# Two passes of rounded parts or one plain fp32 product in half of the array: the gate and up products of a convolution and mixture-of-experts kernel

## The chip, the cores and the metric

The kernel runs on all 8 cores of one Trainium2 chip, each core on four of the 32 images. A core has TensorE (PE; its weight loads are listed as PEld), VectorE (DVE), ScalarE (ACT), GpSimd (POOL) and SyncE (SP, which issues DMAs), each with an instruction stream of its own that is worked off in order. They meet at semaphores. The metric is the device time in microseconds of the slowest core; one execution was taken by the hardware profiler.

## What is computed

A 3x3 convolution with quantized weights and activations, then a block with group norm, a router that picks two of eight experts for each pixel, eight routed experts and a shared one, and a residual:

```python
dqx, dqw = _fake_quant(x, weight)              # x scaled by the maximum of all 32 images
x = conv(dqx, dqw) + bias
t = group_norm(x).transpose(0, 2, 3, 1).reshape(-1, C)         # tokens, C = 64
topw, topi = top_k(softmax(t @ Wg), 2);  gates = scatter(topw / topw.sum())
g = einsum('tc,eci->tei', t, w1) + b1          # gate, I = 128
u = einsum('tc,eci->tei', t, w3) + b3          # up
ye = einsum('tei,eic->tec', silu(g) * u, w2) + b2              # down
out = x + einsum('tec,te->tc', ye, gates) + shared expert of t
```

Images are 56 x 56 with 64 channels.

## The kernel before, in words

**Layout.** An image lies in SBUF as 128 partitions by 1568 columns: 64 channels of the even image rows in partitions 0 to 63, of the odd rows in 64 to 127. The two halves are called parities (`a` = 0, 1). The columns are cut into four tiles of 392 (`TN`). A token is a column of one parity, so gate and up products contract over 64 partitions only.

**Head.** All 32 images are read for the maximum (to about 88 us), the weights are quantized, images 0 and 1 are convolved (to 111.6 us).

**Steps.** Each image then takes 36 steps: steps 0 to 3 are the shared expert on the four tiles, the others the eight experts on each tile in turn. In a step TensorE makes the gate product of both parities (`up_g`) and the up product (`up_u`), ACT makes s = silu(gate) (line 859), DVE makes h = (up + bias) * s (line 1158), TensorE the down product (line 1476), the two parities in the two halves of the array's columns. In steps with k % 4 < 3, ACT and DVE take each parity by itself as soon as it is there (0.59 and 0.63 us), in the fourth both in one instruction of 784 columns. Down products come in groups of four, behind every fourth step.

**Gate and up before.** Both operands are split into a high part, rounded to the reduced format fp32r, and a low part, the rest. For parity a, the tile `toka` or `tokb` holds the high part in one half of the partitions and the low part in the other, and the stacked weights `mw[:, e, w, HIGH or LOW]` stand in both halves; two products over all 128 partitions add up in PSUM:

```python
for part in (HIGH, LOW):
    ins = pe.matmul(out[:, a, 0:TN], mw[:, expert_of(k), w, part, :], tok[par][a][:, tokens(k)],
                    start=(part == HIGH), stop=(part == LOW))
```

A matmul in fp32r is one pass over the array, one in plain fp32 (down, group mean, logits, gate rows) is two passes, and the trace lists every pass. To build the operands the kernel has `t_high` (ACT, in image 0 also GpSimd), `xn_all` or `first_apply` (the unrounded tokens, ACT or DVE), `t_low` (DVE, high subtracted from the unrounded), and for the weights line 834 (ACT) and line 623 (GpSimd).

**Slots.** PSUM has three slots of two banks for gates and ups, used in turn, and two banks `ye` for down products and small products. Gate of step k uses the slot that the up of step k-2 had, up of step k that of gate k-1. So TensorE waits, parity by parity, for h of step k-2 before gate k, and for s of step k-1 before up k:

```python
pe.wait_ge(h_done, 2 * (STEPS * p + k - 2) + a + 1)    # in up_g
pe.wait_ge(s_done, 2 * (STEPS * p + k - 1) + a + 1)    # in up_u
```

**Order.** Everything else is placed by hand at step numbers: of the next image (`AT_...`) and, in image 0, of image 0 itself and of image 1 (`FIRST_...`). The routing chain of an image is: `route` (tokens times Wg, on TensorE), copy by ACT, `logits`, copy, twelve small DVE operations `top2`, `tanh` on ACT, gates on DVE and GpSimd (`gate_values`), `gate_rows` (TensorE), copy, and a trip through DRAM that spreads the gates over the partitions (`store_gates`, `load_gates`, on SP). Before the gates of image 0 are there, its expert outputs wait in a ring of 12 buffers; from step 17 (`FIRST_MIX`) on DVE and GpSimd multiply them with the gates and add them up. In later images the outputs are mixed as they come.

Of the kernel before, what the change touches and what calls it, by code (L numbers as in the profile page):

```python
# [229 lines left out]


def tok_parts(n, tiles, a):

    return 2 * xn_parts(n, tiles) - 1 + a


def conv_moe(nc, x, wT, w13, w2, wg, cb, gns, gnb, b13, b2, group, ident, fold, rev, out):
    ctx = ExitStack()
    with ctx:
# [88 lines left out]
        h_sb = [sb(f"h_{i}", [P, 2, TN]) for i in range(H_RING - 1)]  # L328
        staged = mstage[:].rearrange("p e w i -> p (e w i)")
        h_sb.append(staged[:, 0:2 * TN].rearrange("p (a n) -> p a n", n=TN))  # L330
        ye_sb = [sb(f"yes_{i}", [P, TN]) for i in range(YE_RING - YE_STAGED)]
        ye_sb += [staged[:, (2 + i) * TN:(3 + i) * TN] for i in range(YE_STAGED)]

# [1245 lines left out]
```

## Time and profile before

| | |
|---|---|
| median of 3 runs | 476.15 us (475.1 to 476.9) |
| the profiled execution | 474.3 us, span of its slowest core 472.7 us |
| spans of the eight cores | 469.9 to 472.7 us, granted TensorE clock 0.996 to 0.999 |
| TensorE busy | 378.1 us (80%), 2096 matmul passes |
| DVE, ACT, GpSimd busy | 336.3, 246.5, 242.5 us |
| gate and up passes | 1152, 155.3 + 150.9 us busy |
| down passes | 576 |

Times in the rows are microseconds from the start of the span. The duration of a matmul pass in the trace is longer than its share of the array, since passes overlap: the distance from start to start is what counts. The trace gives neighbouring instructions of one kind as one row with their count.

### The profile page before, as it was taken

The numbers are of one execution on the slowest core, as the hardware profiler recorded it, in microseconds if no ns is written. First come the engines' busy times: TensorE is split into PE (matmuls) and PEld (weight loads), VectorE is DVE, ScalarE is ACT, GpSimd is POOL, SyncE is SP. The second block draws the span as 40 slices with busy tenths as digits, with TensorE's granted clock in tenths as the row PEclk, the third lists the DMA queues.
The fourth block names the chain that finished last, engine by engine and source line by source line (L and its number), as shares of the span: only waits on it lengthen the run. The fifth ranks groups of instructions, "written<-read, shape, count | busy, mean of one in ns | idle before, by whom it ended". The sixth has DMA issues, their size and how long they took to land.

```text
span 472.7 us, 9086 instructions; the slowest of 8 cores (469.9 to 472.7 us)
## 1 busy us (share of the span) xinstructions
PE 378.1 (80%) x2096; PEld 297.0 (63%) x2096; DVE 336.3 (71%) x505; ACT 246.5 (52%) x422; POOL 242.5 (51%) x260
## 2 busy tenths in 40 slices
PE   0000000898999899899999999999999999999994
PEld 0000000797867688588867876986887778687782
DVE  1668677847779568957878688377766877666665
ACT  0000000176698776536885665378756555566561
POOL 7001420053011489898367677524876684477673
PEclk9999999999999999999999999999999999999999
DMA  7999999750002639535706090075062306606520
GB/s 204 293 328 305 324 332 329 224 130 9 2 1 71 144 68 222 138 103 129 172 1 153 3 222 19 9 172 121 1 155 72 82 20 157 141 2 155 119 54 17
DMA packets 12849, 61.50 MB, mean 130 GB/s; under 512 B 2816, under 2 KB 5504, under 8 KB 10624
## 3 DMA queue, kind: packets, MB, share of 16 engines
q1 hardware_dynamic: 10992, 59.01, 46.1%
q10 hardware_dynamic: 1808, 1.93, 1.6%
q8 instruction: 20, 0.33, 0.3%
q14 instruction: 29, 0.24, 0.2%
HBM read 54.91 MB, written 3.61 MB: 124 GB/s over the span
## 4 chain that ended last, share of the span: by engine, by line
PE 72%; DMA 17%; DVE 5%; issue 3%; ACT 1%; SPq 0%; POOLq 0%; DVEq 0%; POOL 0%; ACTq 0%
PE slot L1426 42%; DMA amring<-in_x 15%; PE slot L1476 10%; PE ye L1476 9%; PE slot L1270 7%; DVE amall L937 3%; DMA amring<-gates_d 2%; PE ye L1343 1%; PE ye L1353 1%; DVE h L1158 1%; PE ye L1363 1%; DMA gates_d<-gT 0%; DVE amall L968 0%; ACT s L859 0%; ACT tokb L769 0%
## 5 line engine op out<-in xcount | busy, mean ns | idle before, releaser
L859 ACT ACTIVATE s<-slot,b_sb 128x392 f32<-128x392 f32 (+1 forms) x252 | 148.0, 632 | 67.9 <-PE slot L1426 55.0
L1158 DVE SCALAR_TENSOR_TENSOR h<-slot,b_sb,s 128x392 f32<-128x392 f32 (+1 forms) x203 | 130.5, 680 | 53.9 <-ACT s L859 48.4
L1426 PE MATMUL slot<-toka,mw 128*128 128x392 f32 x576 | 155.3, 351 | 3.6 <-ACT yes L872 1.6
L1426 PE MATMUL slot<-tokb,mw 128*128 128x392 f32 x576 | 150.9, 343 | 0.0
L1426 PEld LDWEIGHTS slot<-toka,mw 128*128 128x128 f32 x576 | 101.7, 188 | 27.0 <-issue 26.3
L1426 PEld LDWEIGHTS slot<-tokb,mw 128*128 128x128 f32 x576 | 104.3, 188 | 3.4 <-issue 2.9
L670 POOL TENSOR_TENSOR pprod<-yes,amring 128x392 f32<-128x392 f32 x51 | 58.7, 1150 | 70.3 <-ACT yes L872 50.4
L684 POOL TENSOR_TENSOR acc<-acc,pprod 128x392 f32<-128x392 f32 x62 | 66.7, 1076 | 12.9 <-POOL pprod L670 12.7
L684 POOL TENSOR_TENSOR acc<-acc,prod 128x392 f32<-128x392 f32 x62 | 65.4, 1055 | 8.9
L937 DVE TENSOR_REDUCE amall<-amring 128x1 f32<-128x1568 f32 x28 | 50.0, 1786 | 20.3 <-DMA amring<-in_x 20.1
L1476 PE MATMUL slot<-h,w_sb 128*64 128x392 f32 x232 | 45.9, 505 | 1.5 <-DVE h L1158 1.5
L1476 PE MATMUL ye<-h,w_sb 128*64 128x392 f32 x232 | 44.3, 492 | 0.0
L872 ACT ACTIVATE yes<-slot,b_sb 128x392 f32<-128x392 f32 x56 | 32.5, 587 | 16.1 <-PE slot L1476 14.2
L1158 DVE SCALAR_TENSOR_TENSOR mstage<-slot,b_sb,s 128x392 f32<-128x392 f32 (+1 forms) x49 | 31.5, 679 | 11.8 <-ACT s L859 11.6
L1392 PE MATMUL ye<-half_sb 128*128 128x128 f32 x46 | 7.2, 326 | 37.5 <-DVE amall L937 37.5
L1371 PE MATMUL ye<-wsum,half_sb 128*128 128x1 f32 x2 | 0.6, 347 | 44.0 <-DVE wsum L948 44.0
L1184 DVE SCALAR_TENSOR_TENSOR prod<-ye,b_sb,amring 128x392 f32<-128x392 f32 x48 | 28.9, 623 | 7.1 <-PE ye L1476 6.5
L1392 PEld LDWEIGHTS ye<-half_sb 128*128 128x128 f32 x46 | 6.8, 238 | 37.9 <-issue 37.9
L798 ACT ACTIVATE q_own<-qtmp,magic_sb 128x784 fp32r<-128x784 f32 x6 | 5.7, 950 | 47.4 <-DVE qtmp L999 47.4
L1476 PEld LDWEIGHTS ye<-h,w_sb 128*64 128x64 f32 x232 | 16.8, 137 | 21.4 <-issue 21.4
L1371 PEld LDWEIGHTS ye<-wsum,half_sb 128*128 128x128 f32 x2 | 0.5, 310 | 44.0 <-issue 44.0
L1476 PEld LDWEIGHTS slot<-h,w_sb 128*64 128x64 f32 x232 | 14.2, 136 | 19.7 <-issue 19.4
(126 smaller groups left out, 366.0 us busy)
## 6 DMA issues: line engine op xcount, KB each, us to landing
amring<-gates_d SPq DMA_DIRECT2D x32, 784.0 KB, 10.7
amring<-in_x SPq DMA_DIRECT2D x29, 784.0 KB, 8.1
out<-acc SPq DMA_DIRECT2D x16, 196.0 KB, 11.0
xin<-in_x SPq DMA_DIRECT2D x3, 784.0 KB, 7.8
q_oth<-q_own SPq DMA_DIRECT2D x6, 391.5 KB, 10.2
amring<-in_x SPq DMA_DIRECT2D x3, 392.0 KB, 6.9
mstage<-in_w ACTq DMA_DIRECT2D x1, 1152.0 KB, 7.6
amring<-in_x SPq DMA_DIRECT2D x2, 196.0 KB, 6.9
```

The lines of the kernel that those rows point to most:

```text
L670: pool.tensor_tensor(pprod[:], ye_sb[k % YE_RING][:], gb[t % 2][:, e - 1, :], ALU.mult).then_inc(mixed_p, 1)
L684: pool.tensor_tensor(acc[t][:], acc[t][:], product(p, k)[:], ALU.add).then_inc(acc_done, 1)
L798: act.activation(q_own[n % 2][:, rows, 1:1 + W], rounded_from(n)[:].rearrange("p (j w) -> p j w", w=W)[:, rows], ACT.Identity, bias=magic_ ...
L859: act.activation(s_sb[k % 2][:, a], g_slot(k)[:, a, 0:TN], ACT.Silu, bias=b13_sb[:, expert_of(k), 0:1]).then_inc(s_done, 1 if halves(k) el ...
L872: act.activation(ye_sb[k % YE_RING][:], down_bank(k)[:, 0:TN], ACT.Identity, bias=b2_sb[:, expert_of(k):expert_of(k) + 1]).then_inc(ye_rea ...
L937: dve.tensor_reduce(amall[:, 0, i * AM_RING + j + 1:i * AM_RING + j + 2], amring[:, j, :], AX.X, ALU.max, apply_absolute_value=True).then_ ...
L1158: dve.scalar_tensor_tensor(h_ring(p, k)[:, a], u_slot(k)[:, a, 0:TN], b13_sb[:, expert_of(k), 1:2], s_sb[k % 2][:, a], ALU.add, ALU.mult). ...
L1184: dve.scalar_tensor_tensor(out, down_bank(k)[:, 0:TN], b2_sb[:, e:e + 1], other, ALU.add, op).then_inc(mixed_v, 1)
L1270: ins = pe.matmul(conv_out[t], cw[:, k, hl, dx].rearrange("p a c -> p (a c)"), (q_own, q_oth)[k][n % 2][:, t * TR:(t + 1) * TR, dx:dx + W] ...
L1392: pe.matmul(ye[0][:, 0:P], half_sb[:], half_sb[:], start=True, stop=True)
L1426: ins = pe.matmul(out[:, a, 0:TN], mw[:, expert_of(k), w, part, :], tok[par][a][:, tokens(k)], start=(part == HIGH), stop=(part == LOW))
L1476: ins = pe.matmul(down_bank(k)[a * C:(a + 1) * C, 0:TN], w2_sb[:, expert_of(k), :], h_ring(p, k)[:, a, :], start=True, stop=True)
```

## The change

Gate and up become one plain fp32 product for each parity: parity a contracts its own 64 partitions, in the rows of the array that belong to them. Both operands are used as they are. So the high and low parts, their operations and their semaphores go; tokens are one tile `tok`, written in one operation per part (image 0: DVE, four tiles; later: ACT, two halves). `route` becomes four fp32 products over 128 partitions that write 64 rows each. The weights' load is issued later, in front of the last maxima. The `AT_` and `FIRST_` tables move the chain: route from step 20 to 11, logits 21 to 15, the top-2 operations from 23..34 to 16..26, gates from 34 to 27; in image 0 the last top-2 operations from 8..10 to 8, gates from 10, 11 to 9, `gate_rows` from 12 to 10. In front of the first convolution, warm-up products of mixed shapes give way to more of one shape.

```diff
-AT_HIGH, AT_XN, AT_LOW = (3, 7, 10, 14), (6, 11), (7, 11, 15, 19)
-AT_QUANT, AT_ROUND, AT_ROUTE, AT_LOGITS = (3, 23), (15, 26), 20, 21
-AT_TOP, AT_TANH = (23, 26, 26, 27, 27, 30, 30, 30, 31, 31, 31, 34), 31
-AT_GATES = 34, 34, 34, 34, 34
+AT_XN = 5, 7
+AT_QUANT, AT_ROUND, AT_ROUTE, AT_LOGITS = (3, 13), (14, 17), 11, 15
+AT_TOP, AT_TANH = (16, 18, 18, 19, 19, 22, 22, 22, 23, 23, 26, 26), 23
+AT_GATES = 27, 27, 27, 27, 27
...
-FIRST_TOP, FIRST_TANH, FIRST_GATES, FIRST_GT = (5, 5, 6, 6, 6, 7, 7, 7, 7, 8, 9, 10), 8, (10, 10, 11, 11, 11), 12
+FIRST_TOP, FIRST_TANH, FIRST_GATES, FIRST_GT = (5, 5, 6, 6, 6, 7, 7, 7, 7, 8, 8, 8), 8, (9, 9, 9, 9, 9), 10
-FIRST_HIGH, FIRST_XN, FIRST_LOW = (7, 9, 11, 15), (10, 14), (11, 11, 15, 19)
+FIRST_XN = 8, 10
-FIRST_SHARED, FIRST_MIX = (11, 13, 14, 15), 17
+FIRST_SHARED, FIRST_MIX = (10, 11, 13, 14), 17
...
-WARM_LOAD, WARM_CHAIN = 17, 6
+WARM_LOAD, WARM_CHAIN = 17, 17
...
-                act.activation(xn[:, part], x1[par][:, part], ACT.Identity,
-                               scale=gain[:, 0:1], bias=shift_sb[:, 0:1]).then_inc(xn_done, 1)
+                act.activation(tok[par][:, part], x1[par][:, part], ACT.Identity,
+                               scale=gain[:, 0:1], bias=shift_sb[:, 0:1]).then_inc(tok_done, 1)
...
-            act.wait_ge(am_read, ALL_IMG - 3)
-            act.dma_start(mstage[:], w13).then_inc(we_in, 16)
+            act.wait_ge(am_read, AM_READS - 1)
+            act.dma_start(w13_sb[:], w13).then_inc(we_in, 16)
...
-            for t in range(EARLY_TOKENS):
-                first_apply(t)
-                for a in range(2):
-                    t_low(0, 0, t, a)
+            dve.wait_ge(affine_done, 1)
+            for t in range(TILES):
+                first_tokens(t)
...
-                for part in (HIGH, LOW):
-                    ins = pe.matmul(out[:, a, 0:TN], mw[:, expert_of(k), w, part, :], tok[par][a][:, tokens(k)],
-                                    start=(part == HIGH), stop=(part == LOW))
-                return ins
+                half = slice(a * C, (a + 1) * C)
+                return pe.matmul(out[:, a, 0:TN], w13_sb[half, expert_of(k), w, :], tok[par][half, tokens(k)],
+                                 start=True, stop=True)
```

How the instructions stand, on TensorE in image 0 from step 8 to the down products behind step 11. L1426 is gate and up, L1363 the gate rows, L1476 down. Before:

```order
81 L1426 MATMUL slot<-toka,mw 128x392 x2
82 L1426 MATMUL slot<-tokb,mw 128x392 x2
83 L1426 MATMUL slot<-toka,mw 128x392 x2
84 L1426 MATMUL slot<-tokb,mw 128x392 x2
85 L1363 MATMUL ye<-ident_sb,gt 64x98 x4
86 L1426 MATMUL slot<-toka,mw 128x392 x2
87 L1426 MATMUL slot<-tokb,mw 128x392 x2
```

This is step 12; steps 8 to 11 stand ahead of it with no small product among them. Now, from step 8 (L1312 is gate and up, L1267 the gate rows, L1247 route of image 1, L1355 down):

```order
24 L1312 MATMUL slot<-tok,w_sb 128x392 x12
25 L1267 MATMUL ye<-ident_sb,gt 64x98 x4
26 L1312 MATMUL slot<-tok,w_sb 128x392 x4
27 L1247 MATMUL ye<-tok,wgb 64x392 x4
28 L1355 MATMUL slot<-h,w_sb 64x392 x4
29 L1355 MATMUL ye<-h,w_sb 64x392 x4
```

The gate rows stand behind step 10 instead of behind step 12, ahead of step 11, and route of image 1 between step 11 and its down products. A step has four products of two passes instead of eight of one.

On DVE, image 0 from h of step 8 to h of step 11. L1119, L1122 and L1125 are the last top-2 operations, L1133 and L1136 the gates, L1158 is h. Before:

```order
64 L1158 SCALAR_TENSOR_TENSOR h<-slot,b_sb,s 128x392 x2
65 L1119 TENSOR_TENSOR eq<-eq,rev_sb 98x256
66 L1158 SCALAR_TENSOR_TENSOR mstage<-slot,b_sb,s 128x392 x2
67 L1122 TENSOR_REDUCE mx<-eq 98x32
68 L1158 SCALAR_TENSOR_TENSOR h<-slot,b_sb,s 128x392 x2
69 L1125 TENSOR_TENSOR oh<-eq,mx 98x256
70 L1133 TENSOR_SCALAR p<-ew 98x32
71 L1136 TENSOR_SCALAR p<-ew 98x32
72 L1158 SCALAR_TENSOR_TENSOR h<-slot,b_sb,s 128x784
```

Now (L1073 is h, L1035 to L1041 the top-2 operations, L1049 and L1052 the gates):

```order
51 L1073 SCALAR_TENSOR_TENSOR h<-slot,b_sb,s 128x392 x2
52 L1035 TENSOR_TENSOR eq<-eq,rev_sb 98x256
53 L1038 TENSOR_REDUCE mx<-eq 98x32
54 L1041 TENSOR_TENSOR oh<-eq,mx 98x256
55 L1073 SCALAR_TENSOR_TENSOR h<-slot,b_sb,s 128x392 x2
56 L1049 TENSOR_SCALAR p<-ew 98x32
57 L1052 TENSOR_SCALAR p<-ew 98x32
58 L1073 SCALAR_TENSOR_TENSOR h<-slot,b_sb,s 128x392 x2
```

All three top-2 operations stand behind h of step 8, and the gates behind h of step 9 instead of step 10.

On ACT, image 0, the same steps; L859 is s, L872 the evicted expert output, L769 and L782 tokens of image 1. Before:

```order
49 L859 ACTIVATE s<-slot,b_sb 128x392 x2
50 L788 ACTIVATE ew<-dl 98x32
51 L859 ACTIVATE s<-slot,b_sb 128x392 x2
52 L769 ACTIVATE tokb<-x_1,shift_sb,gain 64x784
53 L859 ACTIVATE s<-slot,b_sb 128x392 x2
54 L782 ACTIVATE xn<-x_1,shift_sb,gain 128x784
55 L859 ACTIVATE s<-slot,b_sb 128x784
```

Now (L798 is s, L731 tokens, L689 the copies of gate rows and of route):

```order
41 L798 ACTIVATE s<-slot,b_sb 128x392 x2
42 L737 ACTIVATE ew<-dl 98x32
43 L731 ACTIVATE tok<-x_1,shift_sb,gain 128x784
44 L798 ACTIVATE s<-slot,b_sb 128x392 x4
45 L689 ACTIVATE gT<-ye 64x392
46 L731 ACTIVATE tok<-x_1,shift_sb,gain 128x784
47 L798 ACTIVATE s<-slot,b_sb 128x784
48 L689 ACTIVATE lgT<-ye 128x392
```

A token part stands in front of s of step 9, and the second one behind the copy of the gate rows, in front of s of step 11.

## Rows read from the trace of the kernel before

**Rows 1.** The page: busy time by engine, and the chain that ended last.

```profile
PE 378.1 (80%) x2096; PEld 297.0 (63%) x2096; DVE 336.3 (71%) x505; ACT 246.5 (52%) x422; POOL 242.5 (51%) x260
...
PE 72%; DMA 17%; DVE 5%; issue 3%; ACT 1%; SPq 0%; POOLq 0%; DVEq 0%; POOL 0%; ACTq 0%
```

**Rows 2.** Busy time by stretch, image 0: from, to, length, then each engine.

```profile
111.60:123.70 12.10, 10.45 (x54) 7.49 (x53) 10.62 (x20) 7.18 (x13) 0.20 (x1) 1.00 0.01 2
...
152.60:163.60 11.00, 9.23 (x50) 6.71 (x48) 7.29 (x12) 8.22 (x14) 3.66 (x3) 1.00 0.59 138
163.60:174.50 10.90, 10.90 (x67) 8.86 (x65) 6.83 (x11) 8.01 (x15) 9.71 (x10) 1.00 0.53 110
...
183.30:193.80 10.50, 8.93 (x51) 6.88 (x49) 8.63 (x14) 5.77 (x12) 9.31 (x9) 1.00 0.54 129
```

**Rows 3.** Timeline of TensorE, one run of image 1: start, duration, what.

```profile
231.05 0.63 PE L1426 MATMUL slot<-toka,mw 128*128 128x392 f32 x2
...
234.00 0.52 PE L1426 MATMUL slot<-toka,mw 128*128 128x392 f32 x2
234.36 0.53 PE L1426 MATMUL slot<-tokb,mw 128*128 128x392 f32 x2
...
236.49 0.52 PE L1426 MATMUL slot<-tokb,mw 128*128 128x392 f32 x2
236.94 0.88 PE L1476 MATMUL slot<-h,w_sb 128*64 128x392 f32 x4
...
239.73 0.45 PE L1426 MATMUL slot<-toka,mw 128*128 128x392 f32 x1
```

**Rows 4.** Timeline of TensorE, warm-up products in parts of the array.

```profile
88.71 1.59 PE L1379 MATMUL ye<-wstage,half_sb 64*128 64x392 f32 x8 [1.02 <-DVE amall L968]
90.23 0.56 PE L1386 MATMUL ye<-wstage,half_sb 64*64 64x196 f32 x8
```

**Rows 5.** Timeline of ACT in the run of rows 3.

```profile
231.83 1.07 ACT L859 ACTIVATE s<-slot,b_sb 128x392 f32<-128x392 f32 x2 [0.21 <-PE slot L1426]
```

**Rows 6.** Timeline of DVE in the run of rows 3.

```profile
232.64 1.16 DVE L1158 SCALAR_TENSOR_TENSOR mstage<-slot,b_sb,s 128x392 f32<-128x392 f32 x2 [0.56 <-ACT s L859]
234.05 1.16 DVE L1158 SCALAR_TENSOR_TENSOR h<-slot,b_sb,s 128x392 f32<-128x392 f32 x2 [0.25 <-ACT s L859]
```

**Rows 7.** Timelines of DVE and of TensorE around a short wait in image 1.

```profile
285.56 1.06 DVE L1119 TENSOR_TENSOR eq<-eq,rev_sb 98x256 f32<-98x256 f32 x1
...
288.13 1.15 DVE L1158 SCALAR_TENSOR_TENSOR h<-slot,b_sb,s 128x392 f32<-128x392 f32 x2
...
289.42 0.59 PE L1426 MATMUL slot<-tokb,mw 128*128 128x392 f32 x2
```

**Rows 8.** Timelines of DVE and of TensorE, tokens and first steps of image 0.

```profile
107.98 0.48 DVE L1068 TENSOR_SCALAR xn<-x,gain,shift_sb 128x392 f32<-128x392 f32 x1 [0.18 <-DVE shift_sb L1057]
...
118.36 0.60 PE L1426 MATMUL slot<-toka,mw 128*128 128x392 f32 x2 [1.07 <-DVE h L1158]
```

**Rows 9.** Timelines of DVE and of GpSimd, gates of image 0.

```profile
140.16 0.41 DVE L1125 TENSOR_TENSOR oh<-eq,mx 98x256 f32<-98x256 f32 x1
140.68 0.18 DVE L1133 TENSOR_SCALAR p<-ew 98x32 f32<-98x32 f32 x1
...
141.11 0.63 POOL L460 TENSOR_TENSOR gt<-oh,p 98x256 f32<-98x256 f32 x1 [9.17 <-DVE p L1136]
...
142.48 0.91 POOL L465 TENSOR_TENSOR gt<-gt,gr 98x256 f32<-98x256 f32 x1
```

**Rows 10.** The chain that ended last: start, duration, what, gates of image 0.

```profile
146.03 2.11 DMA gates_d<-gT
...
148.71 10.69 DMA amring<-gates_d
```

**Rows 11.** The chain, then the timeline of TensorE, behind step 31 of image 0.

```profile
191.79 1.01 DVE dl L1113
...
193.75 0.59 PE L1426 MATMUL slot<-toka,mw 128*128 128x392 f32 x2 [1.57 <-ACT yes L872]
```

More of the change, by code:

```diff
@@ L91 @@
 YE_RING = 12
-YE_STAGED = 3
 RUN = 4
@@ L304, in conv_moe @@
         shift_sb = sb("shift_sb", [P, 1])
-        xn = sb("xn", [P, POS])
-        tok = [[sb(f"tok{h}_{i}", [P, POS], F32R) for h in "ab"] for i in range(2)]
+        tok = [sb(f"tok_{i}", [P, POS]) for i in range(2)]
         lgT = sb("lgT", [P, TN])
@@ L327, in conv_moe @@
         s_sb = [sb(f"s_{i}", [P, 2, TN]) for i in range(2)]
[L328 to L332, printed above, removed]
+        h_sb = [sb(f"h_{i}", [P, 2, TN]) for i in range(H_RING)]
+        ye_sb = [sb(f"yes_{i}", [P, TN]) for i in range(YE_RING)]
         gb = [amring[:, 2 * i:2 * i + 2, :].rearrange("p r (q n) -> p (r q) n", n=TN) for i in range(2)]
@@ L644, in _ @@
             std(0)
-            def t_high(t, a):
-                part, half = slice(t * TN, (t + 1) * TN), slice(a * C, (a + 1) * C)
-                pool.tensor_scalar(tok[0][a][half, part], x1[0][half, part], gain[half, 0:1], shift_sb[half, 0:1],
-                                   ALU.mult, ALU.add).then_inc(th_first, 1)
-            pool.wait_ge(affine_done, 1)
-            pool.wait_ge(conv_read, TILES)
-            for t in range(HIGH_ON_POOL, TILES):
-                for a in range(2):
-                    t_high(t, a)
             std(1)
@@ L761, in evac, with tokens @@
                                ).then_inc(conv_read, 1)
-            def t_high(n, par, j, a):
-                tiles = TILES // NH if n else 1
-                part, half = slice(j * tiles * TN, (j + 1) * tiles * TN), slice(a * C, (a + 1) * C)
-                act.wait_ge(affine_done, n + 1)
-                act.activation(tok[par][a][half, part], x1[par][half, part], ACT.Identity,
-                               scale=gain[half, 0:1], bias=shift_sb[half, 0:1]).then_inc(th_done, 1)
-            def xn_all(n, par, j):
+            def tokens(n, par, j):
                 part = slice(j * POS // NH, (j + 1) * POS // NH)
@@ L830, in _ @@
                 x_round(1, j)
-            act.wait_ge(we_in, WE_DMAS)
-            for part in (slice(0, FIRST_LOW_W), slice(FIRST_LOW_W, NE)):
-                act.activation(mw[:, part, :, 0, :], mstage[:, part], ACT.Copy).then_inc(mw_high, 1)
             for t in range(TILES):
@@ L838, in _ @@
             group_var(0)
-            for a in range(2):
-                t_high(0, 0, 0, a)
-            evac(1, 1, 0)
-            evac(1, 1, 1)
-            for a in range(2):
-                t_high(0, 0, 1, a)
-            evac(1, 1, 2)
-            evac(1, 1, 3)
+            for t in range(TILES):
+                evac(1, 1, t)
             def silu(p, k):
@@ L908, in body @@
                             expert_out(q, m)
-                    for i in range(2 * NH):
-                        if prep and at_high[i] == k:
-                            t_high(n, npar, i // 2, i % 2)
                     for j in range(NH):
                         if prep and at_xn[j] == k:
-                            xn_all(n, npar, j)
+                            tokens(n, npar, j)
                     if ahead and k in (AT_ROUND if p else FIRST_ROUND):
@@ L1227, in body @@
                             mix(q, q % 2, j)
-                    if p == 0 and k + EARLY_TOKENS < TILES:
-                        first_apply(k + EARLY_TOKENS)
-                        for a in range(2):
-                            t_low(0, par, k + EARLY_TOKENS, a)
                     if p == 0 and k == TILES - 1:
@@ L1244, in body @@
                         small(n, k, True)
-                    for i in range(2 * NH):
-                        if prep and at_low[i] == k:
-                            t_low(n, npar, i // 2, i % 2)
                     for j in range(XH):
@@ L1530 @@
     row = np.arange(P)
-    fold = (row[:, None] // (2 * E) * E + row[:, None] % E == np.arange(GRP * E)[None, :]).astype(np.float32)
+    tile = row // C + 2 * (row % C // (2 * E))
+    column = np.where(row % C < 4 * E, (2 * tile + row % (2 * E) // E) * E + row % E, -1)
+    fold = (column[:, None] == np.arange(GRP * E)[None, :]).astype(np.float32)
     rev = np.broadcast_to(np.arange(E, 0, -1, dtype=np.float32), (RB, E))
```

126 lines of the change are left out of this document (36 added, 90 removed).

## The prediction

> **What bounds the kernel now.** The page comes first [rows 1]. TensorE is busy 80% of the span, the chain that ended last runs over it for 72%. So I split the span into stretches. After 212 us TensorE has no gap to speak of; in image 0 the same table shows where it stands still: 1.65 us in steps 0 to 3, 1.77 in steps 16 to 19, 1.57 in steps 28 to 31 [rows 2] (busy subtracted from the stretch; the stretches go from the first gate product of a run to the next, and the granted clock is 1.00 in all). A step is one expert on one tile (36 an image); a run is four steps, called A to D here, and four down products. The unchanged head (loads, maxima, convolution) reaches to 111.6 us.
>
> The unit that repeats is the run, 36 times. One without disturbance goes from 231.05 to 239.73: 5.89 us of gate and up products to the first down product at 236.94, and 2.79 us of down products, 8.68 in all [rows 3]. The question is what becomes of the 5.89.
>
> **The array's own part.** Now: 32 passes of 0.18 us (two gate steps, 231.05 to 234.00 less the slow first pass, are 16 passes). After: four fp32 products a step, each of two passes, the two parities in different halves of the rows. The trace holds just that shape, as a warm-up of four products: 8 passes, 88.71 to 90.30, the last lasting 0.49, so its start is 1.10 after the first [rows 4]: first pair of passes 0.40, then 0.33 a pair. The halves thus work at once, and a step costs 4 x 0.33 = 1.32 us for 1.43 now. Change of shape: from these products to the next shape 0.42 where 0.33 is the pace (90.23 less 89.81) [rows 4], the same +0.09 that the present array pays from its last pass, 236.67 (236.49 + 0.52 less 0.34), to 236.94 [rows 3]. A run would then be 16 x 0.33 + 0.05 + 0.09 = 5.42: 0.47 less, 17 us over 36 runs. The Trainium skill (TensorEngine Tiling (Array Packing), Overview: Theoretical Speedup) puts the gain of two row tiles at a dimension of 64 or less at up to 2x; the 0.33 a pair agrees, and taken by itself the rule would give the second rival's time.
>
> **What gives it back: the waits of the second parity.** PSUM has three slots. Gate of step k+2 may write only when DVE has finished h of step k, parity by parity. Now, counted from the gate of step A at 231.05: parity 0's s starts at 0.78, h at 1.59, parity 1's h ends at 2.75 (232.64 + 1.16) [rows 5, 6]. TensorE follows the end of h by 0.15 where it does wait: h ends at 289.28 (288.13 + 1.15), the product of parity 1 starts at 289.42 [rows 7]. So parity 1 may start at 2.90, and starts at 3.31 (234.36) [rows 3]: 0.41 to spare. For parity 0 (h ends 0.54 earlier, start at 234.00) it is 0.58.
>
> After, three things use this up. First, parity 0 is complete only after two fp32 passes. Gate A's first pair takes 0.38, a last pass 0.49, so it ends at 0.87; now it ends at 0.63 (row 231.05). All behind it moves by +0.25: parity 1 may start at 3.15. Second, both parities are now wanted together, no longer 0.36 apart. Third, the two steps between are 0.25 shorter: gate C is due at 0.05 + 8 x 0.33 = 2.69. Parity 1 comes 0.46 too late; parity 0 (2.62) is in time. B to D alike: gate B starts at 1.37, its h for parity 1 ends 2.62 after it now (234.05 + 1.16 less 232.59), and 0.30 later after the change (0.82 for 0.52), so D's parity 1 starts at 1.37 + 2.92 + 0.15 = 4.44. Three more passes (0.99) and the change of shape (0.42): first down product at 5.85. **The run costs 5.85 for 5.89.** Of 0.47 us, 0.43 goes into waiting. It makes no difference whether parity 0 runs ahead: the down products need all rows, and can't begin before the later half has drained. The Trainium skill (TensorEngine Tiling (Array Packing), Key Properties) says that a change of tiling mode drains TensorE; the 0.42 above agrees. The down products, their pace and their evictions are untouched: 2.79. Net -0.04 x 36 = -1.4 us.
>
> **Steps 0 to 3 of image 0** (111.63 to the next gate at 123.70, 12.07 us). What disappears are t_high, xn and t_low: three DVE operations a tile in front of h. Today TensorE waits 1.07 us for h at 118.36 alone [rows 8]. After, DVE has written all tokens (four operations of 0.48 from 107.98 [rows 8]) before the convolution ends at 111.6. The run is nominal: 0.09 + 5.85, route 4 x 0.33, three downs 2.1: 9.3. Gain 2.7. What is late next there is ACT's eviction of the last convolution tile: 0.59 behind a product that ends near 111.8, with gate 1 due at 113.1, so in time by 0.4.
>
> **Steps 4 to 7**: mean, variance and logits stand between the products (full array, so two changes of shape each, 0.2 to 0.35), but the waits above absorb them: 9.85 for 9.83.
>
> **Steps 8 to 11: the new wait.** Three of the top-2 operations go to step 8, gates to step 9, gate_rows to step 10 (was 12). Counted from gate 8: DVE is free after h at 2.92; three operations, 0.52 apart as 140.16 and 140.68 are, put h of step 9 to 4.4 and 5.0, p1 to 5.5. GpSimd begins 0.43 after p1 (141.11 less 140.68) and is done at 143.39, 2.71 us after p1 began [rows 9]. So the gates exist at 8.2. TensorE would be at gate_rows at 4.5, or at 5.1, as ACT's first token part (1.03) now delays s of step 9: **3.1 us of waiting** that isn't there today. It also delays ACT's second token part (in order behind the copy of the gates) by some 0.3 against route at step 11. Sum: 5.1 + 3.1 + 0.9 (gate_rows) + 1.4 (step 11) + 0.3 + 1.3 (route, moved here from step 20) + 2.8 = 14.9 for 9.3: +5.6. What it buys: the trip of the gates through memory (store at 146.03, load landed at 148.71 + 10.69 = 159.40 [rows 10], 15 us from gate_rows) ends at about 154 instead of 159.4, ahead of the first mix at step 17, so the wait of 1.77 in steps 16 to 19 goes.
>
> **Rest of image 0.** Steps 12 to 15 9.5 for 9.7 (logits in, gate_rows out). 16 to 19 8.9 for 11.1. 20 to 23: route and logits out (-2.2), but tanh now stands at 23. At step 31 ACT waits in order for DVE's dl (191.79, 1.01 us) and TensorE for ACT until 193.75 [rows 11]; the same comes at 23: 10.3 for 10.8. 24 to 27 8.9 for 8.9; 28 to 31, without that wait, 8.9 for 10.4; 32 to 35 8.9 for 9.2. (8.9 is 8.64 plus 0.3: DVE's mixes behind an A step are no longer free.) With the three parts above the nine runs give 89.4 for 91.35 (111.63 to the convolution at 202.98): **-1.9 us**.
>
> **Images 1 to 3.** 27 runs at -0.04: -1.1. Route twice, -0.2 each; logits twice +0.15. New exposures: tokens (1.03 on ACT) at step 5 delay s of step 6, +0.4 twice; the first top-2 operation at step 16, an A step: 0.42, or 1.06 as one took at 285.56 beside GpSimd [rows 7], against 0.23 us of free time before the next h: +0.6 twice; mean and variance in the first run, whose chain on ACT now delays s: +0.2 twice. Gone: the small wait at 288.9 (0.3) twice. Sum +0.6. The tail keeps its length. Conversions of weights (ACT, GpSimd) ran beside the convolution and were free; the weight load that now starts behind the maxima (at about 88) isn't needed before 111.6: nothing. 6 and 17 warm-up products end before the convolution can start in either case: nothing.
>
> **Sum:** -1.9 + 0.6 = -1.3 on the span, 472.7 to 471.4. The profiled execution took 474.3, 1.6 over its span, and the median of the runs is 476.15; 476.15 less 1.3 is 474.8, say **475 us**. Unknown: 0.05 us in any of the run's terms is 1.8 us; image 0 +-2; so its own range is 471 to 479. A comparison can tell about 0.5% (2.4 us).
>
> **Rival 1, slower: DVE's late work is paid in full.** Slack of 0.41 to 0.63 covers every A and B step now. Afterwards parity 0 has 0.1 and parity 1 less than none, so any operation that DVE does before the first two h of a run moves the run's end by its whole length. Place: DVE, in A steps and at the start of runs after steps with top-2 operations. Example: h started 0.9 late at 288.13 and cost 0.27 [rows 7]; later it costs 0.9. I counted 0.3 a run in image 0 and one operation an image. If every run of images 0 to 2 pays 0.3 more, 27 x 0.3 = +8: 483. It decides from about 0.1 us of delay a run (+2.7). For: 16 mixes in 19 steps of image 0, GpSimd busy for 9.71 of 10.9 us there [rows 2], which is what made the 0.42 us operation one of 1.06. Against: images 1 to 3 have nearly all small work in C and D steps, and t_low's four operations go. Chance 0.22.
>
> **Rival 2, faster: the array's saving arrives.** If parity 1's chain isn't the bound, a run is 5.42: -0.43 x 36 = -15.5: 459. Against: the four durations of that chain are the same in nearly every run. 0.08.
>
> **Rival 3, faster: the gates are ready at gate_rows**, because DVE or GpSimd gets there sooner than today's rows say; -3 us: 472. 0.15.
>
> **Forecast** 0.55. Faster by over 0.5%: 0.11 + 0.08 + 0.12 = 0.31; within: 0.36 + 0.03 + 0.02 = 0.41; slower 0.28. Range 468 to 483.
>
> **What would show it.** A clean run of image 3: 5.85 to the first down product (5.42 says rival 2, over 6.0 rival 1); parity 1's third gate product released by h, 0.4 behind parity 0; gate_rows of image 0 idle 3 us before it, behind GpSimd's gt; no wait for amring at step 17; h at 118 without a wait; TensorE busy falls while the span stays. What would make it wrong: fp32 halves that don't overlap when a semaphore stands between them (each step +1.3), or a lower granted clock.

## The result and the profile after

| | before | after |
|---|---|---|
| median, same chip | 475.52 us | 479.53 us |
| ratio of the undisturbed executions | | 1.0075 (95% interval 1.0052 to 1.0097) |
| profiled execution, span of its slowest core | 474.3, 472.7 us | 479.27, 477.7 us |
| spans of the eight cores | 469.9 to 472.7 us | 473.9 to 477.7 us |
| granted clock | 0.996 to 0.999 | 0.989 to 0.995 |

The kernel became slower by 0.75%, some 3.6 us. The forecast was 475.0, within 0.5% of before. The time lies inside the range of 468 to 483; the direction does not. In two of the five executions of after two cores kept a lower clock for long (498 us); they are left out.

The page of after, to be held against [rows 1]; the first lines are busy time and share, then the granted clock in 40 slices, then the chain that ended last:

```profile
span 477.7 us, 8950 instructions; the slowest of 8 cores (473.9 to 477.7 us)
...
PE 385.0 (81%) x2102; PEld 233.7 (49%) x2102; DVE 318.5 (67%) x485; ACT 231.2 (48%) x404; POOL 221.4 (46%) x235
...
PEclk9999999999988999999999999999999999999998
...
PE 78%; DMA 13%; DVE 5%; issue 1%; POOL 1%; ACT 1%; POOLq 0%; DVEq 0%; SPq 0%; ACTq 0%
```

DVE fell by 18 us, ACT by 15, GpSimd by 21, and the span grew by 5.0. TensorE was to fall and rose by 7. The two 8s in the clock line are the 12th and 13th slice, 131 to 155 us.

The stretches of image 0 on the slowest core, one run each from gate product to gate product (from, to, length, busy time of each engine, granted clock, DMA share, GB/s), as in [rows 2]:

```profile
112.58:121.88 9.30, 9.30 (x53) 5.26 (x52) 6.34 (x11) 6.25 (x11) 0.00 (x0) 1.00 0.01 2
121.88:132.20 10.32, 10.32 (x63) 5.18 (x61) 7.19 (x16) 7.58 (x17) 1.21 (x4) 1.00 0.00 1
132.20:149.76 17.56, 14.60 (x66) 7.29 (x64) 7.54 (x17) 9.20 (x17) 2.07 (x3) 0.81 0.21 52
149.76:159.32 9.56, 9.56 (x59) 5.75 (x57) 7.15 (x11) 6.79 (x13) 2.32 (x2) 1.00 0.65 148
159.32:168.14 8.82, 8.82 (x51) 4.96 (x49) 6.88 (x14) 7.28 (x13) 2.77 (x3) 1.00 0.57 118
168.14:177.90 9.76, 9.49 (x51) 5.06 (x49) 8.26 (x15) 7.01 (x14) 7.60 (x9) 1.00 0.00 0
177.90:187.59 9.69, 9.49 (x51) 5.09 (x49) 9.47 (x17) 6.56 (x12) 8.23 (x7) 1.00 0.85 203
187.59:196.66 9.07, 9.07 (x51) 4.91 (x49) 6.23 (x10) 6.52 (x12) 8.22 (x9) 1.00 0.36 88
196.66:206.34 9.68, 9.55 (x51) 5.12 (x49) 6.80 (x10) 6.52 (x12) 8.49 (x9) 1.00 0.79 175
```

Steps 8 to 11 take 17.56 us (forecast 14.9, before 9.3), at a mean clock of 0.81. TensorE's own rows there (start, duration, what, idle time before and what ended it):

```profile
132.20 5.18 PE L1312 MATMUL slot<-tok,w_sb 64*128 64x392 f32 x24
140.34 1.54 PE L1267 MATMUL ye<-ident_sb,gt 98*64 98x98 f32 x8 [2.96 <-POOL gt L436]
141.80 2.99 PE L1312 MATMUL slot<-tok,w_sb 64*128 64x392 f32 x8
144.72 2.48 PE L1247 MATMUL ye<-tok,wgb 128*64 128x392 f32 x8
```

The wait is the one forecast: 2.96 us for GpSimd's gt (3.1 forecast). What stands behind it was not: the eight passes of step 11 take 2.99 us instead of 1.59, route 2.48 instead of 1.54. TensorE works at half its clock, 1.2 GHz, from 139.8 us, shortly before the wait ends, to 146.7 us. The low clock lasts 6.8 us on cores 0, 1, 2 and 6 and 3.4 us on the others. The mean clock from 130 to 150 us is 0.83 on cores 0, 1, 2 and 6 and 0.91 on cores 3, 4, 5 and 7; there the four steps take 16.94 to 17.70 and 16.13 to 16.19 us.

A clean run of image 3 on the same core, answering to [rows 3] for TensorE and to [rows 5, 6] for ACT and DVE:

```profile
418.15 6.01 PE L1312 MATMUL slot<-tok,w_sb 64*128 64x392 f32 x32
424.09 1.54 PE L1355 MATMUL slot<-h,w_sb 128*64 128x392 f32 x8
425.46 1.49 PE L1355 MATMUL ye<-h,w_sb 128*64 128x392 f32 x8
426.87 0.60 PE L1312 MATMUL slot<-tok,w_sb 64*128 64x392 f32 x2
```

```profile
419.23 1.07 ACT L798 ACTIVATE s<-slot,b_sb 128x392 f32<-128x392 f32 x2 [1.57 <-PE slot L1312]
```

```profile
419.99 1.16 DVE L1073 SCALAR_TENSOR_TENSOR h<-slot,b_sb,s 128x392 f32<-128x392 f32 x2 [0.88 <-ACT s L798]
421.30 1.16 DVE L1073 SCALAR_TENSOR_TENSOR h<-slot,b_sb,s 128x392 f32<-128x392 f32 x2 [0.16 <-ACT s L798]
```

First down product 5.93 us behind gate A (418.16 to 424.09), the next run 8.72 behind (426.87 less 418.15). Before: 5.89 and 8.68. Forecast: 5.85 and 8.64. Busy TensorE hides the waits here: a row holds both halves, and while one half waits the other works.

Where the 4 us lie: the time from an image's first gate product to the next image's (image 3: to the end), added up from the median of each run over the eight cores:

| image | before | after | difference | forecast |
|---|---|---|---|---|
| 0 | 100.41 | 102.52 | +2.1 | -1.9 |
| 1 | 91.90 | 92.21 | +0.3 | |
| 2 | 81.66 | 82.64 | +1.0 | |
| 3 | 86.40 | 86.77 | +0.4 | 1 to 3 together: +0.6 |

Sum +3.8. (The medians of whole images are the same within 0.03 us, save for image 0 before, 100.15: the waits of its steps 16 to 19 differ from core to core, 9.61 to 11.06 us.) The rest of the 5.0 on the span is the head: the first gate product comes at 110.2 to 112.1 us on the cores before and 110.1 to 112.6 after, depending on when a core's last load lands; that is not the change's.

### The profile page after: what moved, and what is told of

It reads as the page before. It is cut to its first block, busy times and chain, and to the rows that moved or that the text cites. A ratio compares the mean times of both kernels' runs of the same rounds, so it can differ in the third digit from the quotient of the medians.

```text
span 477.7 us, 8950 instructions; the slowest of 8 cores (473.9 to 477.7 us)
## 1 busy us (share of the span) xinstructions
PE 385.0 (81%) x2102; PEld 233.7 (49%) x2102; DVE 318.5 (67%) x485; ACT 231.2 (48%) x404; POOL 221.4 (46%) x235
## 4 chain that ended last, share of the span: by engine, by line
PE 78%; DMA 13%; DVE 5%; issue 1%; POOL 1%; ACT 1%; POOLq 0%; DVEq 0%; SPq 0%; ACTq 0%
PE slot L1312 45%; DMA amring<-in_x 13%; PE slot L1355 11%; PE ye L1355 10%; PE slot L1176 8%; DVE amall L873 4%; PE ye L1280 2%; PE ye L1247 1%; PE ye L1267 1%; PE ye L1257 1%; DVE h L1073 1%; ACT s L798 0%; DVE acc L1110 0%; PE ye L1238 0%; POOLq L219 0%
## 5 line engine op out<-in xcount | busy, mean ns | idle before, releaser
L1312 PE MATMUL slot<-tok,w_sb 64*128 64x392 f32 x1152 | 224.8, 506 | 0.6 <-DVE h L1073 0.5
L1073 DVE SCALAR_TENSOR_TENSOR h<-slot,b_sb,s 128x392 f32<-128x392 f32 (+1 forms) x252 | 161.9, 679 | 78.2 <-ACT s L798 67.3
L798 ACT ACTIVATE s<-slot,b_sb 128x392 f32<-128x392 f32 (+1 forms) x252 | 147.9, 631 | 85.5 <-PE slot L1312 79.7
L1312 PEld LDWEIGHTS slot<-tok,w_sb 64*128 64x128 f32 x1152 | 138.6, 186 | 79.1 <-issue 43.4
L628 POOL TENSOR_TENSOR pprod<-yes,amring 128x392 f32<-128x392 f32 x62 | 64.7, 1044 | 90.7 <-ACT yes L811 71.5
L642 POOL TENSOR_TENSOR acc<-acc,pprod 128x392 f32<-128x392 f32 x62 | 65.1, 1050 | 13.0 <-POOL pprod L628 12.3
L1355 PE MATMUL slot<-h,w_sb 128*64 128x392 f32 x288 | 55.3, 503 | 0.0
L1355 PE MATMUL ye<-h,w_sb 128*64 128x392 f32 x288 | 53.5, 492 | 0.0
L811 ACT ACTIVATE yes<-slot,b_sb 128x392 f32<-128x392 f32 x67 | 38.9, 587 | 20.1 <-PE slot L1355 18.2
L1280 PE MATMUL ye<-half_sb 128*128 128x128 f32 x68 | 10.3, 328 | 38.3 <-DVE amall L873 38.3
L1355 PEld LDWEIGHTS ye<-h,w_sb 128*64 128x64 f32 x288 | 20.7, 137 | 26.7 <-issue 26.7
L1355 PEld LDWEIGHTS slot<-h,w_sb 128*64 128x64 f32 x288 | 17.8, 136 | 31.4 <-issue 31.2
L1176 PE MATMUL slot<-q_own,cw 128*128 128x392 f32 x96 | 20.3, 352 | 0.1
## 6 DMA issues: line engine op xcount, KB each, us to landing
q_oth<-q_own SPq DMA_DIRECT2D x6, 391.5 KB, 12.3
```

The source lines that it names most:

```text
L628: pool.tensor_tensor(pprod[:], ye_sb[k % YE_RING][:], gb[t % 2][:, e - 1, :], ALU.mult).then_inc(mixed_p, 1)
L642: pool.tensor_tensor(acc[t][:], acc[t][:], product(p, k)[:], ALU.add).then_inc(acc_done, 1)
L798: act.activation(s_sb[k % 2][:, a], g_slot(k)[:, a, 0:TN], ACT.Silu, bias=b13_sb[:, expert_of(k), 0:1]).then_inc(s_done, 1 if halves(k) el ...
L811: act.activation(ye_sb[k % YE_RING][:], down_bank(k)[:, 0:TN], ACT.Identity, bias=b2_sb[:, expert_of(k):expert_of(k) + 1]).then_inc(ye_rea ...
L1073: dve.scalar_tensor_tensor(h_ring(p, k)[:, a], u_slot(k)[:, a, 0:TN], b13_sb[:, expert_of(k), 1:2], s_sb[k % 2][:, a], ALU.add, ALU.mult). ...
L1176: ins = pe.matmul(conv_out[t], cw[:, k, hl, dx].rearrange("p a c -> p (a c)"), (q_own, q_oth)[k][n % 2][:, t * TR:(t + 1) * TR, dx:dx + W] ...
```

## The experiments

Each was run beside the kernel before on the same chip, where its median was 472.3 to 473.8 us; ratios are to it. The kernel after stands at 1.0075 by the same measure. Run lengths are medians over the cores unless a core is named.

### Gate rows two steps later

```diff
-FIRST_... FIRST_GT = ..., (9, 9, 9, 9, 9), 10
+FIRST_... FIRST_GT = ..., (9, 9, 9, 9, 9), 12
```

> The kernel after, but gate_rows of image 0 stands behind step 12 again (as before the change), with the gates still computed at step 9. Theory 1 (steps 8 to 11 are long, 17.56 us, because TensorE stands still 3 us at gate_rows and then works at a lower granted clock): both go; steps 8 to 11 take 10.5 to 11, gate rows add 0.9 to steps 12 to 15, the trip of the gates through memory ends 4 us later and brings 1 to 2 us of waiting back before step 20; granted clock 1.00 from 130 to 150 us; together 4 to 5 us less than after, 475. Rival (the later trip costs as much as the wait did, TensorE waits 5 us or more for the ring in steps 16 to 23): 479, no change.

Measured: 473.48 us, ratio 0.9997 (0.9986 to 1.0008), so 0.8% under after. Steps 8 to 11: 11.19 us; 12 to 15: 10.57; 16 to 19: 9.53 instead of 8.82. Granted clock of the stretch, then the wait that came back:

```profile
130.00:150.00 20.00, 20.00 (x112) 11.21 (x112) 13.34 (x27) 14.44 (x27) 2.08 (x3) 1.00 0.07 18
```

```profile
159.15 1.54 PE L1355 MATMUL slot<-h,w_sb 128*64 128x392 f32 x8 [1.30 <-DVE h L1073]
```

That is core 4. The wait is 1.1 to 2.0 us on four cores and under 0.9 on the others; the longest, on core 2, with the clock at 1.00 before and behind it:

```profile
158.68 1.54 PE L1355 MATMUL slot<-h,w_sb 128*64 128x392 f32 x8 [2.01 <-DVE h L1073]
```

On core 4, DVE's product ahead of that h waited for the gates' trip:

```profile
157.79 0.57 DVE L1102 TENSOR_TENSOR prod<-yes,amring 128x392 f32<-128x392 f32 x1 [1.64 <-DMA amring<-gates_d]
```

Theory 1 holds: image 0 falls from 102.52 to 98.81. One number, 10 for 12, turned the change from even to slower.

### The wait filled with work

```diff
+    for _ in range(12):
+        pe.matmul(aux(n, "gates")[:, 0:P], half_sb[:], half_sb[:], start=True, stop=True)
     pe.wait_ge(gates_done, n + 1)
```

> The kernel after with 12 products of ones, never read, on TensorE in the wait ahead of gate_rows of image 0 (their bank is the one that gate_rows then writes). Theory 1a (the standstill of TensorE takes the clock down, and this costs the four slower cores 3.4 us at 0.83 mean clock in 130 to 150 us, the others 1.8): the gates are as late as ever, but gate_rows takes 0.82 instead of 1.54, step 11 runs at 0.33 a pair of passes, granted clock 1.00; steps 8 to 11 take 14.5 to 15, and the time falls by 2 to 3 us to 477. Rival (the clock falls for another reason, such as the new shape or the load of the DMAs in that stretch): the clock stays at 0.83 or 0.91 and the time at 479.5, or rises with the products' own length.

Measured: 475.9 us, ratio 1.0047 (1.003 to 1.0064). The same place on core 6:

```profile
136.33 2.94 PE L1266 MATMUL ye<-half_sb 128*128 128x128 f32 x24
139.36 0.86 PE L1270 MATMUL ye<-ident_sb,gt 98*64 98x98 f32 x8
140.15 1.59 PE L1315 MATMUL slot<-tok,w_sb 64*128 64x392 f32 x8
141.88 1.54 PE L1247 MATMUL ye<-tok,wgb 128*64 128x392 f32 x8
```

```profile
130.00:150.00 20.00, 19.77 (x119) 12.20 (x117) 10.68 (x23) 13.31 (x25) 2.08 (x3) 1.00 0.22 56
```

The gates come no sooner, but the clock stays at 1.00 (2.4 GHz) and steps 8 to 11 take 14.77 us on every core, 0.13 from the 14.9 of the forecast. So the standstill of TensorE, and nothing in the new shape or the DMAs, took the clock down; that cost 1.4 us on four cores and 2.2 to 2.9 on the others. The whole time fell by 0.3%, some 1.3 us, where 2 to 3 were expected: the wait itself is still there, only filled.

### The sooner place in the kernel before

```diff
-FIRST_TOP = (..., 8, 9, 10); FIRST_GATES, FIRST_GT = (10, 10, 11, 11, 11), 12
+FIRST_TOP = (..., 8, 8, 8); FIRST_GATES, FIRST_GT = (9, 9, 9, 9, 9), 10
```

> The kernel before with the last top-2 operations, the gates and gate_rows of image 0 where the change puts them (steps 8, 9, 10), everything else as before. Theory 1 (the loss in steps 8 to 11 belongs to these four numbers, not to the new products): TensorE stands still 2.5 to 3 us at gate_rows, the granted clock in 130 to 150 us falls to 0.83 to 0.91, steps 8 to 11 grow from 9.3 to 15 to 16.5; steps 12 to 15 lose gate_rows (-0.9), the waits of steps 16 to 19 go (-1.5 to -1.8); together 3 to 5 us slower than before, ratio 1.007 to 1.01. Rival (with the longer steps of the split products the gates are in time, and only the sooner trip is seen): ratio 0.996 to 1.000.

Measured: 494.72 us, ratio 1.0432 (1.0397 to 1.0468), far over the 1.007 to 1.01 expected. In each of its seven executions (494.1 to 496.3 us) four to six cores kept a clock of 0.81 for long, in the profiled one from about 150 to 310 us; what brings that about is not shown. The place of the loss is therefore read on cores 0 and 1, which did not. Core 0:

```profile
141.08 1.21 PE L1363 MATMUL ye<-ident_sb,gt 98*64 98x98 f32 x6 [3.53 <-POOL gt L465]
```

```profile
130.00:150.00 20.00, 16.47 (x76) 10.71 (x73) 11.15 (x22) 12.28 (x22) 2.64 (x6) 0.83 0.10 26
```

The same wait, even longer, and the same fall of the clock, without one of the new products. Steps 8 to 11 take 16.51 us on the mean of these two cores, image 0 105.9 instead of 100.0 on the same two cores: +5.9, over the 3 to 5 expected. The wait and the fall of the clock belong to the table of numbers.

### The tables of before for images 1 to 3

```diff
-AT_XN = 5, 7;   ... AT_ROUTE, AT_LOGITS = ... 11, 15;  AT_TOP = (16, ...);  AT_GATES = 27, ...
+AT_XN = 6, 11;  ... AT_ROUTE, AT_LOGITS = ... 20, 21;  AT_TOP = (23, ...);  AT_GATES = 34, ...
```

> The kernel after with the step numbers of before for images 1 to 3 (tokens at steps 6 and 11, route 20, logits 21, top-2 from 23, gates 34), image 0's own as after: the new products without the sooner chain. Theory 2 (the sooner chain buys nothing in images 1 to 3, since nobody waits for those gates, and its work at steps 5, 16 and 18 is paid): 1 to 2 us less than after, 478; runs 4 to 7 of images 1 and 2 fall from 9.1 to 9.4 to 8.8. Rival (the sooner chain is worth something): slower than after, 480 or more.

Measured: 476.54 us, ratio 1.0066 (1.005 to 1.0082): no difference from after that can be told, and the runs show why. Steps 4 to 7 fall as expected (9.09 to 8.72 in image 1, 9.37 to 9.07 in image 2), but route and logits in one run make 11.23 where they cost 10.04 + 9.56 - 8.72 = 10.88 apart, and the last run of image 1 takes 19.13 instead of 18.58 with the gates at 34. Images 0 to 3 together: 365.1 for 364.1, although steps 8 to 11 were 0.45 shorter here; images 1 to 3 alone: 262.7 for 261.6. My theory that the sooner chain buys nothing fell: it buys what its exposures cost, and a little more.

### Four places moved

```diff
-FIRST_GT = 10;  AT_XN = 5, 7;  AT_TOP = (16, 18, 18, ...)
+FIRST_GT = 11, behind route of image 1;  AT_XN = 6, 7;  AT_TOP = (18, 18, 18, ...)
```

> The kernel after with four places moved: gate_rows of image 0 behind step 11 and behind route of image 1 (not behind step 10), the tokens of images 2 and 3 at steps 6 and 7 (not 5 and 7), their first top-2 operation at step 18 (not 16). Expected: no clock drop and a wait of at most 0.5 us at gate_rows, steps 8 to 11 at 11.5 to 12.3, no wait in steps 16 to 19 (8.8), and 0.3 us less in each of steps 4 to 7 and 16 to 19 of images 1 and 2: 5 us less than after, 1 us less than before (ratio 0.997 to 0.999). Rival (operations moved out of A and B steps cost the same where they go): the ratio stays at the 0.9997 of the kernel with gate_rows behind step 12.

Measured: 470.48 us, ratio 0.995 (0.9936 to 0.9963): faster than both kernels, 1.2% under after. Steps 4 to 7 of images 1 and 2: 8.72 and 9.07 (0.3 to 0.4 less each, as expected); 16 to 19: 9.07 for 9.15 and 8.72 for 8.80 (0.3 expected, 0.08 got). Steps 8 to 11: 13.01, more than the 12.3 expected. Steps 20 to 27 of image 0 also fell, by 1.1 us together, which was not expected: on core 2 the mix between h of A and h of B in steps 20 to 23 takes 0.77 us where it takes 1.37 in the kernel after. TensorE on core 0:

```profile
136.75 1.54 PE L1247 MATMUL ye<-tok,wgb 128*64 128x392 f32 x8
139.25 0.77 PE L1267 MATMUL ye<-ident_sb,gt 98*64 98x98 f32 x7 [0.96 <-ACT lgT L689]
```

GpSimd's gt was done at 137.67 us; the wait is a new one, for ACT's copy of the route product that now stands just ahead. It lasts 0.96 us, and the clock stays at 1.00.

### Shorter h, shorter s, and both

From image 1 on, h (or s, or both) of the single parities is computed on 196 of 392 columns; the rest is left stale, so these kernels return wrong values and serve for timing alone. TensorE's work is unchanged. The edit for h, shortened; that for s is alike:

```diff
+    cols = TN // 2 if p and halves(k) else TN
-    dve.scalar_tensor_tensor(h_ring(p, k)[:, a], u_slot(k)[:, a, 0:TN], ...
+    dve.scalar_tensor_tensor(h_ring(p, k)[:, a, 0:cols], u_slot(k)[:, a, 0:cols], ..., s_sb[k % 2][:, a, 0:cols], ...
```

> The kernel after, but from image 1 on h of the single parities (steps A to C) is computed on 196 of the 392 columns, so each takes some 0.33 instead of 0.63 us; the rest of h is left stale. TensorE's work is the same. Theory 3 (in a run the second parity's wait for h gives back what the array saved): h of parity 1 ends 0.5 sooner, gate C needs no wait, and a clean run of image 3 falls from 8.72 to 8.2 to 8.35. Rival (the products themselves are slower than I took them, and the run is bound by the array): 8.72 stays.

> The kernel after, but from image 1 on s of the single parities (steps A to C) is computed on 196 of 392 columns, so each takes some 0.3 instead of 0.58 us; the rest of s is left stale, h is whole. Theory 3b (of the 0.47 us that a run loses against the array, 0.28 is the up product of parity 1 in step B waiting for s of step A, which ACT makes 0.49 behind parity 0's, and 0.19 is gate C waiting for h): the wait for s goes, the one for h nearly stays, a clean run of image 3 falls from 8.72 to 8.40 to 8.50. Rival (only the waits for h count, as I forecast): 8.6 to 8.72.

> The kernel after with both s and h of the single parities on 196 of 392 columns from image 1 on, the rest stale. Theory 3b: no wait is left in a run, and it costs what the array takes: 16 x 0.33 + 0.10 for the first pass + 0.09 for the change of shape + 2.79 of down products = 8.25 us. Rival (something else in the array or TensorE's queue is slower): stays near the 8.53 of the kernel with only h short.

> The kernel before with the same cut of s and h as in the kernel with both short, for the other side of the comparison. Theory 3b (before the change nothing in a clean run waited for s or h): 8.68 to 8.69 us stays in a clean run of image 3. Rival (the run before was bound by these chains too, so that both kernels would gain): 8.3 to 8.5.

What is compared is a clean run of image 3, where the clock is 1.00 in each:

| | gate A to first down | run |
|---|---|---|
| after | 5.93 | 8.72 |
| after, s short | 5.93 | 8.71 |
| after, h short | 5.74 | 8.53 |
| after, both short | 5.52 | 8.31 |
| before | 5.89 | 8.68 |
| before, both short | | 8.68 |

The rows of TensorE with both short (core 3):

```profile
415.08 5.59 PE L1314 MATMUL slot<-tok,w_sb 64*128 64x392 f32 x32
420.60 1.54 PE L1357 MATMUL slot<-h,w_sb 128*64 128x392 f32 x8
421.97 1.49 PE L1357 MATMUL ye<-h,w_sb 128*64 128x392 f32 x8
423.38 0.93 PE L1314 MATMUL slot<-tok,w_sb 64*128 64x392 f32 x4
```

and with h short (core 2):

```profile
419.89 5.81 PE L1313 MATMUL slot<-tok,w_sb 64*128 64x392 f32 x32
425.64 1.54 PE L1356 MATMUL slot<-h,w_sb 128*64 128x392 f32 x8
```

So the array's saving is there: 8.31, with 0.41 us of waits on top in the kernel after and none before, where the same cut changed nothing. Two chains of parity 1 hold it, and each covers the other. Without the wait for h, the up product of step B still waits for s of step A (ACT makes parity 1's 0.48 us behind parity 0's), and 0.22 of the 0.41 remain. Without the wait for s, gate C waits for h as long as ever: 8.71. My theory 3b, that 0.28 us would go with s alone, fell; the first one, that all of it would go with h alone (8.2 to 8.35), fell too. The forecast's own view, that the end of h is what binds, is right as far as it goes: removing s changes nothing.

### A delay of known size in both kernels

```diff
                     hidden(p, k)
+                    if p == N_IMG - 1 and k % RUN == 0:
+                        dve.tensor_tensor(lg2[:], oh1[:], oh1[:], ALU.mult)
+                        dve.tensor_tensor(eq[:], oh1[:], oh1[:], ALU.mult)
```

> The kernel after with two idle DVE operations (98 x 256, some 0.33 us each) between h of step A and h of step B in every run of image 3; their results are never read. They push h of step B back by about 0.5 us. Theory 4 (after the change a run has no slack left, so a delay of h in the first steps of a run is paid in full, as in the slower rival of the forecast): a clean run of image 3 goes from 8.72 to 9.1 to 9.2. Rival: it stays within 0.1 of 8.72.

> The kernel before with the same two DVE operations at the same places. Theory 4 (before, h of step B had 0.4 to 0.5 us to spare): a clean run of image 3 stays at 8.68 to 8.75. Rival (both kernels pay): 9.0 or more.

The whole time of the first, 509.6 us, is not used, since the clock was low in images 0 and 1; image 3 ran at 1.00. DVE there, in the second and the fourth run (core 2):

```profile
421.09 0.41 DVE L1139 TENSOR_TENSOR lg<-oh 98x256 f32<-98x256 f32 x1
421.42 0.42 DVE L1140 TENSOR_TENSOR eq<-oh 98x256 f32<-98x256 f32 x1
...
440.26 1.04 DVE L1139 TENSOR_TENSOR lg<-oh 98x256 f32<-98x256 f32 x1
441.23 1.23 DVE L1140 TENSOR_TENSOR eq<-oh 98x256 f32<-98x256 f32 x1
```

In the fourth GpSimd is at work beside them. So one edit gave several sizes of delay. How late h of step B came, and what the run cost more than a clean one:

| | h of B later by | run longer than a clean one by |
|---|---|---|
| after, run 2 | 0.42 | 0.42 |
| after, run 3 | 1.32 | 1.30 |
| after, runs 4 to 8 | 1.87 | 1.87 |
| before, runs 2 and 6 | 0.32 | 0.00 |
| before, runs 4, 5, 7, 8 | 1.15 | 0.74 to 0.79 |
| before, run 3 | 1.52 | 1.15 |

Before, 0.36 to 0.41 us of every longer delay were free; after, nothing is. Theory 4 holds. The expected lengths, 9.1 to 9.2 after and 8.68 to 8.75 before, held only for the short delays (9.14, and 8.69 twice), as the operations became longer than I took them.

## Why the prediction failed, point by point

Three terms turned the forecast gain into a loss: the lower clock behind the new wait, which had no price; small work on TensorE and late h, which the waits were to absorb and which are now paid in full; and the run itself, taken 0.08 us too short.

**The array's part of a run.** Forecast 16 x 0.33 + 0.05 + 0.09 = 5.42; measured with no waits 5.52. The pace of 0.33 and the change of shape to the down products (0.42 for 0.33) are right. The term that was mis-sized is the first pair of passes: 0.43 for 0.33, +0.10 and not +0.05; and the halves end 0.06 apart. The forecast's own row held it: the last pass started 1.10 behind the first [rows 4], and 1.10 - 2 x 0.33 leaves 0.44 for the first pair; even the 0.40 taken for it makes +0.07.

**The waits that give it back.** Forecast 0.43; measured 0.41 (8.72 less 8.31). Gate C of parity 1 was to start 3.15 behind gate A and starts at 3.14, released by h. Gate D of parity 1 was to start at 4.44, released by h of B, and starts at 4.53: that h has long ended (421.30 + 1.16 less 418.15 is 4.31), but parity 1 is still at C, where the pass behind the wait took 0.40 instead of 0.33 (3.14 + 0.40 + 3 x 0.33 = 4.53). That is the step that failed: I took the release for the start and didn't carry parity 1's own passes on from C. All of the run's miss lies here: 5.93 for 5.85, 8.72 for 8.64. The forecast also missed that parity 1 waits for s in step B; as the table shows, that wait lies in the shadow of the other. The sign of the run's term hung on this: against 8.68 the change loses 0.04 a run where I had it win 0.04. Over the 27 runs of images 1 to 3 that makes 2.2 us at most; in the kernel before, runs 2 to 8 of image 3 took 8.68 to 8.76, so 8.68 is the short end.

**Steps 0 to 3**: 9.30, forecast 9.3. Right, with no wait for h.

**Steps 4 to 7**: 10.32, forecast 9.85. Small products over the whole array stand between the halves' products, and each step pays:

```profile
124.24 1.59 PE L1312 MATMUL slot<-tok,w_sb 64*128 64x392 f32 x8
125.75 0.38 PE L1232 MATMUL ye<-mv,group_sb 128*128 128x1 f32 x2
126.07 1.59 PE L1312 MATMUL slot<-tok,w_sb 64*128 64x392 f32 x8
```

A step takes 1.83 us from gate to gate here, 0.51 over 1.32. "The waits above absorb them" was the failing step: in this run there was no wait left to absorb them. The same shows in the first run of images 1 and 2, 9.55 for 9.17: +0.4 where I had +0.2.

**Steps 8 to 11**: the step that failed most. Forecast 14.9, measured 17.56 on the slowest core. The wait (3.1 forecast, 2.96 measured) and the chain to it were right, and with the clock held up the four steps take 14.77. What the forecast left unpriced is the lower clock behind the wait. It named a lower granted clock as what would make it wrong, but gave it neither a place nor a price, though the place was the one standstill that the change makes. Rival 3, gates ready at gate_rows, was not the case.

**The rest of image 0**: 12 to 15 9.56 for 9.5 and 16 to 19 8.82 for 8.9, so the wait for amring went as forecast. 20 to 23 9.76 for 10.3, but not by the forecast's way: TensorE had no wait for ACT's tanh there, the whole excess over 8.72 is a late h of B. 24 to 27, 28 to 31 and 32 to 35 9.69, 9.07 and 9.68 for 8.9 each: +1.7 in all. In 20 to 27 and in 32 to 35 one of DVE's mixes stands between h of A and h of B, as this one of steps 20 to 23, between 169.97 and 172.34:

```profile
169.97 1.16 DVE L1073 SCALAR_TENSOR_TENSOR h<-slot,b_sb,s 128x392 f32<-128x392 f32 x2 [1.29 <-ACT s L798]
171.04 1.37 DVE L1102 TENSOR_TENSOR prod<-yes,amring 128x392 f32<-128x392 f32 x1
172.34 1.15 DVE L1073 SCALAR_TENSOR_TENSOR h<-slot,b_sb,s 128x392 f32<-128x392 f32 x2
```

h of B comes 1.05 us late and the run costs 1.04 more than a clean one. That is rival 1's mechanism, and the two kernels with the delay show it exactly. (In 28 to 31 no mix stands there; h of A comes 0.35 us late, as told below.) Its size was not the forecast's 0.3 us a run but that of the operation. I gave the mechanism a chance of 0.22 and kept only 0.3 us a run of it in the main case.

**Images 1 to 3.** The tokens at step 5 cost 0.37 and 0.30 us, read from what their move to step 6 gave back (forecast 0.4 twice). The first top-2 operation at step 16 cost 0.08 by the same reading (forecast 0.6). The last run of image 1 became 0.55 shorter, which no step of the forecast had. It had no term for this either: in five runs (28 to 31 of image 0, 16 to 19 of image 1, 4 to 7 and 28 to 31 of image 2, 20 to 23 of image 3) h of A or of B starts some 0.35 us later than in a clean run, and the run is as much longer, beside what the tokens and the top-2 operation cost it. The four of them in images 1 to 3 make 1.4 us; in image 3 it is nearly all of the +0.4. In the last one DVE starts h of B only 0.50 us after its last work, where a clean run has 0.16 (row 421.30 above):

```profile
439.09 1.16 DVE L1073 SCALAR_TENSOR_TENSOR h<-slot,b_sb,s 128x392 f32<-128x392 f32 x2 [0.50 <-ACT s L798]
```

The kernel before has such a late h too, in steps 24 to 27 of image 2 (0.61 idle where its clean runs have 0.29), but there the run takes 8.67 us, no more than a clean one:

```profile
362.98 2.23 DVE L1158 SCALAR_TENSOR_TENSOR h<-slot,b_sb,s 128x392 f32<-128x392 f32 x4 [0.61 <-ACT s L859]
```

What makes h late there is not shown.

**Head**: unchanged, as forecast. The convolution starts 4.32 us behind DVE's first operation on the gathered maxima on all cores of both, so the 17 warm-up products and the later weight load cost nothing.

**Sum.** At the median of the cores image 0 is 4.0 us worse than forecast (1.8 of them the clock, 16.56 for 14.77; 2.8 on the slowest core) and images 1 to 3 are 1.1 worse: 5.1 us, from -1.3 to +3.8. Some 0.8 of the 4.0 lie in the baseline: the forecast took before's steps 16 to 19 from the slowest core (11.06 us), while the median core took 10.28, so the wait that went was smaller there.
